# Second step of a graph network: the product with U moved ahead of the flags, adjacency and attention blocks regrouped

**Profile.** The page is one execution under the profiler, slowest core; times in us unless marked ns, Lnnn a source line. Parts: engine busy times, 40 slices in busy tenths (PEclk is TensorE's granted clock), DMA queues, the critical chain, the costliest instruction groups (busy, mean ns, idle before and its releaser), DMA issues.

```text
span 3103.7 us, 60728 instructions
## 1 busy us (share of the span) xinstructions
PE 2658.7 (86%) x19762; PEld 1938.2 (62%) x19762; DVE 2388.2 (77%) x5879; ACT 1865.5 (60%) x1867; POOL 561.7 (18%) x1159
## 2 busy tenths in 40 slices
PE   4488888888876389899888998898599998998999
PEld 2266666666652255555555555555488887887888
DVE  5698888888876788887878888888677776776565
ACT  4688888888854787777777777772322222343333
POOL 0333343433310222221222212220000000000000
PEclk9799999999997699999999999999799999999999
DMA  4223233232321022222222222226233333544564
GB/s 162 88 94 136 108 120 118 110 132 96 137 85 35 14 79 66 68 81 70 71 65 77 77 75 69 63 82 183 77 121 121 121 121 122 170 162 157 188 218 161
DMA packets 205123, 333.55 MB, mean 107 GB/s; under 512 B 93680, under 2 KB 151792, under 8 KB 205040
## 3 DMA queue, kind: packets, MB, share of 16 engines
q1 hardware_dynamic: 205040, 332.51, 32.7%
HBM read 240.84 MB, written 60.95 MB: 97 GB/s over the span
## 4 chain that ended last, share of the span: by engine, by line
issue 36%; PE 30%; DVE 18%; POOLq 8%; DVEq 5%; POOL 2%; ACT 1%; DMA 0%; ACTq 0%; SPq 0%
PE acc L1628 4%; PE acc L1629 4%; PE acc L1630 4%; PE acc_z L1628 3%; PE acc_z L1630 3%; PE acc_z L1629 3%; DVE cand L1075 3%; DVEq L1175 2%; DVE pb L1068 2%; DVE pb L1153 1%; DVE late L1068 1%; DVE late L1153 1%; PE acc_p L1633 1%; PE acc_p L1634 1%; POOLq L554 1%
## 5 line engine op out<-in xcount | busy, mean ns | idle before, releaser
L1628 PE MATMUL acc<-m0h,a_h 128*128 128x257 f16 (+1 forms) x1352 | 372.2, 275 | 34.2 <-issue 28.4
L1579 PE MATMUL acc_p<-m0h,pt 128*128 128x257 f16 x1352 | 381.8, 282 | 1.5 <-ACT pt L676 1.5
L1581 PE MATMUL acc_p<-m0h,pt 128*128 128x257 f16 x1352 | 377.3, 279 | 0.0
L1580 PE MATMUL acc_p<-m0l,pt 128*128 128x256 f16 x1352 | 376.0, 278 | 0.0
L676 ACT ACTIVATE pt<-acc 128x512 f16<-128x512 f32 (+1 forms) x416 | 226.8, 545 | 242.1 <-PE acc L1555 111.5
L1630 PE MATMUL acc<-m0h,a_l 128*128 128x257 f16 (+1 forms) x1352 | 370.7, 274 | 0.0
L1629 PE MATMUL acc<-m0l,a_h 128*128 128x256 f16 x1352 | 369.5, 273 | 0.0
L1628 PE MATMUL acc<-wide,a_h 128*128 128x512 f16 (+1 forms) x1014 | 349.7, 345 | 9.3 <-DVE wide L1416 8.2
L1629 PE MATMUL acc<-wide,a_h 128*128 128x512 f16 (+1 forms) x1014 | 349.7, 345 | 0.0
L1630 PE MATMUL acc<-wide,a_l 128*128 128x512 f16 (+1 forms) x1014 | 349.6, 345 | 0.0
L731 ACT ACTIVATE dump<-e,minus_one 128x3327 f16<-128x3327 f32 x104 | 319.9, 3076 | 0.6
(11 more groups left out here) (352 smaller groups left out, 6998.9 us busy)
## 6 DMA issues: line engine op xcount, KB each, us to landing
a<-adj_t SPq DMA_DIRECT2D x104, 832.0 KB, 5.0
pt<-adj_t SPq DMA_DIRECT2D x52, 832.0 KB, 4.5
da_h<-a_h SPq DMA_DIRECT2D x52, 416.0 KB, 2.6
da_l<-a_l SPq DMA_DIRECT2D x52, 416.0 KB, 3.8
a_h<-da_h SPq DMA_DIRECT2D x52, 416.0 KB, 3.3
a_l<-da_l SPq DMA_DIRECT2D x52, 416.0 KB, 3.9
a<-adj_n SPq DMA_DIRECT2D x26, 832.0 KB, 4.5
pt<-adj_n SPq DMA_DIRECT2D x26, 832.0 KB, 4.6
```

The source lines that it names most:

```text
L1579: mm(acc_p[:, 0:D + 1], ph, m0h[:, kt, 0:D + 1], start=kt == 0, stop=False)
L1580: mm(acc_p[:, 0:D], ph, m0l[:, kt, :], start=False, stop=False)
L1581: last = mm(acc_p[:, 0:D + 1], pl, m0h[:, kt, 0:D + 1], start=False, stop=kt == T - 1)
L1628: mm(acc[:, 0:width], wh, mh, start=(pass_no > 1 and kt == 0), stop=False)
```

**Timings so far.**

- median of three runs: 3106.22 us (3103.72 to 3109.72)
- profiled execution: 3105.89 us
- span of its profile: 3103.7 us
- TensorE matmul busy: 2658.7 us (86%)
- VectorE busy: 2388.2 us (77%)
- ScalarE busy: 1865.5 us (60%)
- GpSimd busy: 561.7 us (18%)
- granted TensorE clock, mean: 0.95
- frames of the second step, 1300 to 2000 us: 17 flag sums from 1301.5 to 1997.8 us, 43.5 us a frame

**Task.**

```python
for s in range(STEPS):                      # 2
    A = _adj_from_feats(Xa, W1, W2, W3)     # logits, nucleus (top-p 0.9) mask, softmax
    Xf = Rf @ Xf                            # row-normalised adjacency
    Xb = Rb @ Xb                            # adjacency over its column sums
    Xa = A @ Xa                             # attention
    Z = Z + (Xf @ U1[s] + Xb @ U2[s] + Xa @ U3[s])
Y = X + Z
```

**Change tried.** In `between1` the first eight attention blocks move from behind the third pair's transposes to behind the second pair's subtraction, with two adjacency blocks; the product with U of tile `f - 2` takes their old place. The third pair's later slots hold two adjacency blocks and one. Behind the flags come seven adjacency blocks (before: three) and then all eighteen remaining attention blocks, and the last logits end the frame. The wait on `kept_ready` ahead of the product is gone.

```diff
                         elif (n, half) == (1, 1):
-                            adjacent(14, 20)
+                            attend(0, 8)
+                            adjacent(14, 16)
                         elif (n, half) == (2, 0):
-                            attend(0, 8)
-                            adjacent(20, 21)
+                            if ready > 1:
+                                u_products(f - 2)
                         elif (n, half) == (2, 1):
-                            adjacent(21, 22)
+                            adjacent(16, 18)
                         elif (n, half) == (3, 0):
-                            adjacent(22, 23)
+                            adjacent(18, 19)
                         else:
                             sum_flags(s, f)
-                            adjacent(23, T)
-                            attend(8, 20)
+                            adjacent(19, T)
+                            attend(8, T)
                             last_logits()
-                            attend(20, T)
-                            if ready > 1:
-                                pe.wait_ge(kept_ready, s * T + f + 1)
-                                u_products(f - 2)
```

**Effect.** The edit saved 2.2% of the run time.

The kernel after took 3038.32 us (median of four runs, 3036.55 to 3040.97), the kernel before 3105.56 us beside it (3103.72 to 3109.72): a ratio of 0.9784, 95% interval 0.977 to 0.9799, 67 us less. The profiled execution took 3039.4 us, its span is 3037.3 us. An order was changed, not an amount of work.

The account below looks back on a forecast made before the run. VectorE and TensorE waiting for each other at each frame's end was taken as the bound: 3.57 - 0.4 = 3.2 us over 23 frames, 73 us, lowered to 71, gives 3035 us, range 3019 to 3068.

Parts of the forecast that it names:

- The step that carried it: Second step, end of frame: z gets a frame of lead, so VectorE's wait of 3.57 us should go.
- The added cost: Between flags and last logits: 10.7 us of blocks, logits some 0.7 us later, VectorE loses perhaps 0.3 us.
- The size: Second step: 3.57 - 0.4 = 3.2 us for each of 23 frames, 73 us, lowered to 71.
- waits between TensorE and ScalarE: Second step: some of the 73 us may go to these; the sum doesn't price them, hence 71.
- the number of frames: Second step: the saving of 3.2 us was counted for each of 23 frames.
- The regrouping: Around the flags: seven adjacency and eighteen attention blocks behind them, 10.7 us; ahead, 3.9 us of product replaces four blocks, 2.6 us.
- The way to slower: Mid-frame: moved product waits for transposed operands, holding back hand-offs, flags, logits; 5 us a frame gives 3138 us; slower 0.08.

Follow-up runs that it names:

- the regrouping alone: Kernel after with the product with U back at the end of the frame; seven adjacency blocks and all later attention stay between flags and logits: 3057.82 us.

**Why the prediction was right.**

**The step that carried it.** The forecast was 3035 us; 3038.3 us came. It said that VectorE's wait of 3.57 us a frame for z, the product with U, would go, since the product gets a lead of a frame. The trace confirms the wait and its end: 75.6 us in 22 frames before, none after. The main cause was shown by doing that half alone: with only the product moved ahead of the flags, and all else in the old order, the kernel took 3029.4 us against 3104.0 us of the kernel before. VectorE's work and its wait for z set the frame, and the product was the end of what led to z. The wait on `kept_ready` that was taken out with it had delayed the product in the last two frames only, by 0.5 us each.

**The added cost.** The forecast priced the seven adjacency and eighteen attention blocks that now stand between flags and logits at 10.7 us, and took off 0.4 us a frame for logits that come late to VectorE (0.3 in its text). The trace of after has 10.5 us from flags to logits, and a VectorE wait for them of 0.4 us in every other frame, 0.2 us on average; the kernel before had 0.1 us of such waits. This cost is small and avoidable: with the product alone moved, VectorE waited 0.5 us for logits in all 22 frames.

**The size.** 73 us were added up, as 3.2 us for 23 frames, and lowered to 71 for waits between TensorE and ScalarE; 67 came. The term that was mis-sized most is the number of frames. In the twenty frames that still make logits (from frame 3 to 23, 870.57 us before and 803.21 us after) each became 3.37 us shorter, more than priced; the last two, at the end of the step, together gained only 0.8 us; z had been waited for only 1.8 and 2.2 us there. The wait itself was read rightly: 3.57 us from sixteen frames, 3.58 us in the twenty; VectorE keeps a gap of 0.28 us ahead of z that the wait had covered. Of waits between TensorE and ScalarE nothing was lost that the trace shows: TensorE waited 0.3 us for ScalarE from 1140 to 2020 us. Too small a price for a frame, too many frames and a cost at the end of the step, told next, partly cancel, so that the forecast came within 4 us is in part luck.

**What the sum left out: the end of the step.** Behind frame 25 VectorE reads back the rows already done. In the kernel after:

```profile
2056.29 0.16 DVE L1144 CAST flag_i<-acc_z 128x1 int32<-128x1 f32 x1
...
2072.48 4.34 DVE L862 BATCH_NORM_STATS2 cand<-e 128x6 f32<-128x256 f32 x13 [7.05 <-DMA e<-d_y]
```

16.2 us from one to the other, 7.05 of them waiting for a load. In the kernel before the same row:

```profile
2136.39 4.34 DVE L862 BATCH_NORM_STATS2 cand<-e 128x6 f32<-128x256 f32 x13 [2.40 <-DMA e<-d_y]
```

12.2 us behind its own read of the flag (2124.21). SyncE, which issues the loads, tells why. In the kernel after:

```profile
2058.38 0.33 SPq L350 DMA_DIRECT2D a_h<-da_h  x1
2058.81 0.38 SPq L351 DMA_DIRECT2D a_l<-da_l  x1
...
2061.29 0.39 SPq L440 DMA_DIRECT2D e<-d_y  x1
```

In the kernel before:

```profile
2122.02 0.33 SPq L350 DMA_DIRECT2D a_h<-da_h  x1
...
2124.93 0.39 SPq L440 DMA_DIRECT2D e<-d_y  x1
```

In both, `e<-d_y` follows 2.9 us behind the load of the last adjacency half, as the program has them in this order, and that load waits until TensorE has used its buffer. The change put seven blocks of that use behind the flags instead of three: four blocks more are 2.6 us, and another 1.7 us came from blocks that ran at half clock, 1.28 us each, behind an idle of 1.94 us that TensorE had ahead of these flags. So `e<-d_y` was issued 5.0 us behind the read of the flag, where the kernel before issued it 0.7 us behind. With the product alone moved, and the old three blocks behind the flags, it was 0.7 us too (2053.08 behind 2052.35). That costs the kernel after 4 us at this point; some of it is caught up later, since the spans end 66.4 us apart.

**A part of the gain has another name than the forecast gave it.** Part of the wait for z was TensorE's own half clock behind its idle time. With useless matmuls in that idle time, in the old order, the kernel took 3075.2 us, 29 us less than before. In the twenty frames with logits that is 1.70 of the 3.37 us a frame: about half of the gain can be had by the clock alone. The forecast had taken the wait from the rows, half clock included, and so needed no term for it.

**The regrouping.** The forecast took it as what makes room. It is a second way to shorten the same wait: with the regrouping alone, and the product left last, the kernel took 3057.8 us and the wait for z was 0.3 us a frame, but for two of 4.1 and 5.8 us at the end of the step. Both halves shorten one wait, so they do not add, and on top of the moved product the regrouping brought no gain: the whole change took 3038.3 us, the product alone 3029.4. They ran beside different runs of the kernel before and their intervals (0.977 to 0.9799, 0.9742 to 0.9775) just overlap; the traces have 3.7 us of the difference in the 22 frames and 3.6 us in the end told above (16.2 us against 12.6).

**The way to slower** in the forecast was that the moved product might wait for its transposed operands. In the frame read they had 9 us to spare, and TensorE waited for them in none of the 22 frames. SyncE's queue of the kernel after, in the frame around 1480 us:

```profile
1471.19 1.55 SPq L410 DMA_TRANSPOSE late<-r6l  x1
1474.78 0.52 SPq L399 DMA_DIRECT2D r6h<-wide  x1
```

L399 is issued only when the transposes have landed, so they were there by 1474.78; the product's first matmul started at 1483.56.

**What to carry to other kernels.**

When two engines wait for each other once a loop, do not go by the busy shares alone: in the kernel after TensorE shows 86% and VectorE 79%, and yet less work on TensorE did not shorten the loop. Follow what each engine waits for last back to where that chain began, and move off the chain whatever has a buffer and a lead of its own; one such piece may be enough, and further moves then only shift other deadlines, here the logits and a load that SyncE issues behind another. A wait read from a trace can contain the lower clock that followed an earlier idle, as filling that idle showed here, so it must not be priced a second time. Work that fills a wait is not always a burden: taking it away, as with the shortened product, can make the loop slower.

**What the runs showed that was not expected.**

Useless work made a kernel faster: 32 matmuls of 256 columns a frame, 3.5 us, took 29 us off, with the granted clock at 1.00 instead of 0.68 behind the former idle. And less work made one slower: ten twelfths of the product left out of the kernel after cost 17 us, because waits of 1.69 and 2.15 us came in its place and adjacency blocks behind them ran at 1.2 GHz, 1.28 us each. That fell on every second frame (VectorE waited 16.5 us for logits in eleven odd frames and 5.1 us in eleven even ones); in the others the second wait was 0.4 us, and why they take turns stays open. So does why with the regrouping alone an idle of 2.06 us was followed by the lower clock in some frames and not in others, and one of 2.14 us not in the frame between.
